# Two graph layers on eight cores: source columns through one transpose, side work of the value stage moved, another closing order, and the flag read ahead of the wait for the stores

## The diff under test

- The matmuls that made the source terms as rows are gone. Instead `sd` holds source and destination terms as two planes, the source plane (128 x 32) is transposed once per batch, split into high and low part in `src_rows` (64 x 128), and a head is spread by eight matmuls with one broadcast column of `pick` each, where there were two with `head_pick`.
- `bias_rows` and `twos` have 128 rows, where they had 33.
- In the value stage the `gated_low` operations, `check_adj` of the last two tiles and GpSimd's second subtraction for `cols_lo` stand in other places.
- In the closing order, head 2 is divided and added on VectorE behind the last mask.
- The wait for the stores stands behind the read of the flag.

```diff
-        bias_rows = sb("bias_rows", [33, D], F16)
-        twos = sb("twos", [33, P], F16)
+        bias_rows = sb("bias_rows", [P, D], F16)
+        twos = sb("twos", [P, P], F16)
...
-            sp.wait_ge(stored, (B - 1) * 32 + len(CLOSING_STORES) * 16)      # sync, end of the fast path
...
             # gpsimd, main
+                    if t == 7:
+                        prepare_next(1)
                     scale_rows(b, t)
...
                     if t == 7:
                         finish_last(1)
-                        prepare_next(1)
                 if closing(b):
-                    for h in range(H - 1):
+                    for h in range(H - 2):
                         divide(b, h)
-                        if h >= 1:
-                            add_relu(h - 1)
-                if closing(b):
-                    add_relu(H - 2)
+                        add_relu(h)
...
             # scalar, value stage
-                def rows_part(pair):
-                    act.wait_ge(rows_ready, b * PAIRS + pair + 1)
-                    nc.scalar.activation(src_rows[0:H, row_cut(pair)], row_ps(pair), ACT.Copy, scale=1 / SCALE).then_inc(rows_high, 1)
+                def high_rows():
+                    act.wait_ge(src_turned, b + 1)
+                    nc.scalar.activation(src_rows[0:NODE_ROWS], sd_turned, ACT.Copy).then_inc(rows_high, 1)
...
+                    if t == 2:
+                        check_adj(RT - 2)
                     if t < RT:
                         x1_part(t)
-                    if t == RT + 1:
-                        rows_part(PAIRS - 1)
                     if t >= 2:
                         take_values(t - 2)
-                    if t in (4, 6):
-                        check_adj(RT - 4 + t // 2)
-                    if t % 2 and 3 <= t < RT + 1:
-                        rows_part((t - 3) // 2)
+                    if closing(b) and t == 4:
+                        check_adj(RT - 1)
+                high_rows()
...
+                    if not closing(b) and n == 28:
+                        check_adj(RT - 1, x1_hi.rearrange('p t c q -> p (t c q)'))
...
             # tensor, value(t)
-                    for n, (cols, w, c) in enumerate(terms):
-                        last = nc.tensor.matmul(row_ps(t // 2)[:, t % 2 * P:(t % 2 + 1) * P], w[:, c, D:D + H], cols[:, t, c, :],
-                                                start=(n == 0), stop=(n == len(terms) - 1))
-                    if t % 2 == 1:
-                        last.then_inc(rows_ready, 1)
...
             # tensor, spread(h)
-                    for half in range(2):
-                        last = nc.tensor.matmul(ps[:, SRC_BANK + half, :], head_pick[:, h, :], src_rows[:, half * HN:(half + 1) * HN],
+                    for t in range(RT):
+                        last = nc.tensor.matmul(banks(SRC_BANK, 2)[:, t * P:(t + 1) * P],
+                                                pick[:, t * H + h:t * H + h + 1].to_broadcast([2 * NODE_ROWS, P]), src_rows[:],
                                                 start=True, stop=True)
...
                 fill(0, 4)
+                pe.wait_ge(sd_ready, (b + 1) * RT)
+                nc.tensor.transpose(sd_turned, sd[:, 0].rearrange("p t h -> p (t h)"), ident[:]).then_inc(src_turned, 1)
                 pe.wait_ge(peaks_ready, b + 1)
...
             # vector, value stage
                 split_x1(3)
-                split_rows(0)
                 split_x1(4)
                 finish_last(("normalise", RT // 2))
                 split_x1(5)
                 finish_last(("normalise", RT // 2 + 1))
+                split_x1(6)
                 prepare_next(0)
-                split_rows(1)
-                split_x1(6)
                 finish_last(("normalise", RT // 2 + 2))
                 split_x1(7)
+                prepare_next(6)
                 finish_last(("normalise", RT // 2 + 3))
-                split_rows(2)
...
-                split_rows(PAIRS - 1)
+                split_rows()
...
             # vector, the steps and the closing
-                    if h >= 1 and t == 5:
+                    if h >= 1 and t == 5 and not (closing(b) and h == H - 1):
                         invert(b, h - 1)
-                    if closing(b) and h >= 2 and t == 6:
-                        add_closing(h - 2)
+                    if closing(b) and h == 2 and t == 6:
+                        add_closing(0)
+                if closing(b):
+                    invert(b, H - 2)
+                    finish_closing(H - 2)
+                    add_closing(1)
...
+            def finish_closing(h):
+                own = closing_out[:, :, h, :]
+                dve.drain()
+                nc.vector.scalar_tensor_tensor(own, attended[:, :, h, 0:F], 0.0, x1_by_head[:, :, h, :], ALU.max, ALU.add)
+                dve.wait_ge(closing_grown, h + 1)
+                dve.drain()
+                nc.vector.scalar_tensor_tensor(own, closing_exp[:, :, h, :], 1.0, own, ALU.min, ALU.add)
...
             def close():
+                finish_closing(H - 1)
                 nc.vector.tensor_reduce(least[:], attended[:, :, :, F], AX_XY, ALU.min)
-                own = closing_out[:, :, H - 1, :]
-                add_closing(H - 2)
-                dve.wait_ge(closing_grown, H)
-                nc.vector.scalar_tensor_tensor(own, closing_exp[:, :, H - 1, :], 1.0, x1_by_head[:, :, H - 1, :], ALU.min, ALU.add)
...
         def when_flagged(eng, program):
             raw = eng.value_load(flag_sb[0:1, 0:1])
             with eng.If(raw > 0):
+                eng.wait_ge(fast_stored, stores_counted(B))
                 program(eng)
         @block.sync
         def _(sp):
             when_flagged(sp, sync_program)
+            sp.wait_ge(fast_stored, stores_counted(B))
```

More of the change, by code:

```diff
@@ L29, with stores_counted, fast_path @@
 NEG_INF = -1e9
-def fast_path(nc, x_tiles, xT_halves, adjT, adjT_halves, gates, bias, W, WT_tiles, a_tiles, a_src, out, flag_sb):
+CLOSING_STORES = 4
+def stores_counted(batches):
+    return (batches - 1) * 32 + CLOSING_STORES * 16
+def fast_path(nc, x_tiles, xT_halves, adjT, adjT_halves, gates, bias, W, WT_tiles, a_tiles, a_src, out, flag_sb, stored):
     B, _, RT, D = x_tiles.shape
@@ L107, in fast_path @@
         minus_one = sb("minus_one", [P, 1])
-        head_pick = sb("head_pick", [64, H, P], F16)
+        pick = sb("pick", [64, RT * H], F16)
         cols_hi = sb("cols_hi", [P, KT, N], F16)
@@ L138, in fast_path @@
         values = sb("values", [P, RT, H, F1])
-        sd = sb("sd", [P, RT, 2, H])
+        sd = sb("sd", [P, 2, RT, H])
         peaks_wide = sb("peaks_wide", [P, P])
@@ L155, in fast_path @@
         edge_rhs = sb("edge_rhs", [P, 2, RT, H, F1], F16)
-        src_rows = sb("src_rows", [64, N], F16)
+        src_rows = sb("src_rows", [2 * RT * H, P], F16)
         boosted = sb("boosted", [P, RT, F1])
@@ L215, in score_banks @@
             return banks(6 if t == 0 else 2 * ((t + 1) % 2), 2)
[L217 to L227, removed]
+        NODE_ROWS = RT * H
+        sd_turned = ps[0:NODE_ROWS, 2, 0:P]
+        CLOSING_STEP = RT // CLOSING_STORES
         SRC_BANK = 4
@@ L263, in fast_path @@
         adj_in = [sem(f"adj_in{n}") for n in range(RT)]
-        stored = sem("stored")
         out_free = sem("out_free")
@@ L300, in fast_path @@
         ones_set = sem("ones_set")
-        rows_ready = sem("rows_ready")
+        src_turned = sem("src_turned")
         values_ready = sem("values_ready")
@@ L434, in store_closing @@
             def store_closing():
-                for t0 in CLOSING_STORES:
+                for t0 in range(0, RT, CLOSING_STEP):
                     cut = slice(t0, t0 + CLOSING_STEP)
@@ L452, in _ @@
             nc.gpsimd.memset(ident_half[:], 0.0)
-            nc.gpsimd.memset(head_pick[:], 0.0)
             pool.drain()
@@ L458, in _ @@
             for part in range(2):
+                own = slice(NODE_ROWS * part, NODE_ROWS * (part + 1))
                 pool.drain()
-                block_of = head_pick[32 * part:32 * part + 32]
-                nc.gpsimd.affine_select(out=block_of, in_=block_of, compare_op=ALU.not_equal, fill=1.0,
-                                        base=0, pattern=[[-1, H], [0, P]], channel_multiplier=1)
+                nc.gpsimd.tensor_copy(pick[own], ident_half[own, own])
             pool.drain()
-            nc.gpsimd.memset(a_wide[:], 0.0)
-            nc.gpsimd.memset(src_rows[:], 0.0).then_inc(pool_consts, 1)
+            nc.gpsimd.memset(a_wide[:], 0.0).then_inc(pool_consts, 1)
             pool.wait_ge(consts_made, 1)
@@ L714, in check_x, with check_adj @@
                     act.drain()
-                def check_adj(t):
+                def check_adj(t, unused=unused):
                     if b == 0 and t >= 1:
@@ L778, in take_values @@
                     product = ps[:, 4 + t % 2, :]
-                    nc.scalar.activation(sd[:, t], product[:, D:DX].rearrange("p (s h) -> p s h", s=2), ACT.Copy, scale=1 / SCALE
```

(76 more changed lines are left out.)

## The program it belongs to

```python
# layer 0
e0 = leaky(einsum('bid,bjd->bij', x * a0, x))        # adj holds 0 and 1 only
alpha = sigmoid(where(adj == 1, e0, -big))
x = layernorm(x + einsum('bij,bjd->bid', alpha, x) + bias)
# layer 1: H = 4 heads of F = 64
Wh = (x @ W).reshape(B, N, H, F)
e_src, e_dst = einsum('bnhf,hf->bnh', Wh, a_src), einsum('bjhf,hf->bjh', Wh, a_dst)
e = leaky_relu(e_src[:, :, None] + e_dst[:, None])   # slope 0.2
alpha = softmax(where(adj > 0, e, -1e9), axis=2)
out = layernorm(x + elu(einsum('bijh,bjhf->bihf', alpha, Wh)))
```

## Baseline

| | before |
|---|---|
| median of 3 runs | 251.82 us |
| profiled execution, its own time | 251.89 us |
| its span (slowest core; the cores have 249.3 to 250.1) | 250.1 us |
| TensorE busy | 214.1 us (86%) |
| VectorE busy | 200.1 us (80%) |
| ScalarE busy | 186.1 us (74%) |
| GpSimd busy | 66.6 us (27%) |
| mean granted TensorE clock, by core | 0.961 to 0.971 |
| chain that ended last, by engine | PE 38%, DVE 22%, issue 12%, ACT 8% |

### One profiled run, no edit

The page is one execution under the profiler, slowest core; times in us unless marked ns, Lnnn a source line. Parts: engine busy times, 40 slices in busy tenths (PEclk is TensorE's granted clock), DMA queues, the critical chain, the costliest instruction groups (busy, mean ns, idle before and its releaser), DMA issues.

```text
span 250.1 us, 7413 instructions; the slowest of 8 cores (249.3 to 250.1 us)
## 1 busy us (share of the span) xinstructions
PE 214.1 (86%) x3052; PEld 178.3 (71%) x3052; DVE 200.1 (80%) x461; ACT 186.1 (74%) x287; POOL 66.6 (27%) x94
## 2 busy tenths in 40 slices
PE   8696999999998989997979879999999999798000
PEld 8354678886636989997867658777679999798000
DVE  2896689866679999999969599986699999986950
ACT  2779999773867998976699976858689999682130
POOL 6323354464000000000053785632000020506030
PEclk9998899999999999999999999999999999999755
DMA  5999204002994000000000000020200000000031
GB/s 119 285 307 312 75 4 143 30 0 85 275 301 184 3 3 3 3 3 3 5 3 0 0 3 0 3 85 0 86 3 4 3 3 3 3 4 3 0 130 45
DMA packets 7521, 15.75 MB, mean 63 GB/s; under 512 B 795, under 2 KB 3132, under 8 KB 7228
## 3 DMA queue, kind: packets, MB, share of 16 engines
q1 hardware_dynamic: 7340, 15.24, 19.8%
q10 hardware_dynamic: 144, 0.00, 0.0%
HBM read 13.15 MB, written 2.10 MB: 61 GB/s over the span
## 4 chain that ended last, share of the span: by engine, by line
PE 38%; DVE 22%; issue 12%; ACT 8%; DVEq 7%; POOL 4%; DMA 2%; ACTq 2%; POOLq 1%; SPq 0%
PE ps L1133 13%; PE ps L1018 8%; PE ps L1137 5%; PE ps L1052 4%; DVE weights L1433 4%; PE ps L978 3%; DMA x_cols<-in_xT_halves 2%; PE ps L1047 2%; DVEq L1318 2%; DVE weights L1428 1%; DVE gated_lo L1259 1%; ACT edge L672 1%; ACT alpha L823 1%; DVE edge_rhs L1460 1%; PE ps L1032 1%
## 5 line engine op out<-in xcount | busy, mean ns | idle before, releaser
L1133 PE MATMUL ps<-step_rhs,weights 128*128 128x130 f16 x1024 | 82.8, 219 | 4.8 <-DVE weights L1433 4.6
L1133 PEld LDWEIGHTS ps<-step_rhs,weights 128*128 128x128 f16 x1024 | 63.5, 97 | 6.9 <-DVE weights L1433 3.4
L1137 PE MATMUL ps<-edge_rhs,edge 128*128 128x65 f16 x768 | 67.2, 193 | 0.0
L823 ACT ACTIVATE alpha<-weights,dst_steep 128x1024 bf16<-128x1024 f32 x58 | 62.6, 1138 | 6.2 <-DVE weights L1433 5.4
L1137 PEld LDWEIGHTS ps<-edge_rhs,edge 128*128 128x128 f16 x768 | 58.9, 97 | 0.0
L1018 PE MATMUL ps<-x_parts,weights 128*128 128x256 f16 x384 | 45.3, 275 | 2.3 <-DVE x_rows L1316 2.3
L1018 PEld LDWEIGHTS ps<-x_parts,weights 128*128 128x128 f16 x384 | 37.3, 99 | 7.2 <-issue 2.6
L515 POOL TENSOR_TENSOR values<-alpha,values 128x896 f16<-128x896 f32 (+7 forms) x15 | 19.2, 1279 | 86.1 <-ACT alpha L660 72.0
L1433 DVE TENSOR_TENSOR weights<-alpha,edge 128x1024 f16<-128x1024 bf16 x58 | 39.4, 700 | 0.6 <-ACT alpha L823 0.6
L580 POOL TENSOR_TENSOR prod_full<-prod_full,inv_sum 128x512 f32<-128x512 f32 x4 | 5.3, 1335 | 49.9 <-DVE inv_sum L1557 49.9
L723 ACT ACTIVATE step_rhs<-adj_cols,minus_one 128x1024 f16<-128x1024 int32 x16 | 18.2, 1141 | 0.4
(11 more groups left out here) (194 smaller groups left out, 404.6 us busy)
## 6 DMA issues: line engine op xcount, KB each, us to landing
adj_cols<-in_adjT SPq DMA_DIRECT2D x9, 512.0 KB, 11.9
adj_cols<-in_adjT_halves SPq DMA_DIRECT2D x6, 512.0 KB, 13.2
x_cols<-in_xT_halves SPq DMA_DIRECT2D x4, 512.0 KB, 6.1
x_rows<-in_x_tiles SPq DMA_DIRECT2D x2, 1024.0 KB, 12.5
out<-prod_leak SPq DMA_DIRECT2D x2, 512.0 KB, 3.0
out<-x_rows SPq DMA_DIRECT2D x4, 256.0 KB, 2.5
adj_cols<-in_adjT_halves SPq DMA_DIRECT2D x2, 256.0 KB, 11.4
W_ext<-in_W SPq DMA_DIRECT2D x1, 256.0 KB, 14.4
```

The lines of the kernel that those rows point to most:

```text
L823: nc.scalar.activation(above[:, k % RING, :], src_all[:, h, :], ACT.Relu, bias=dst_steep[:, t, h:h + 1], scale=STEEP).then_inc(above_ready, 1)
L1133: last = nc.tensor.matmul(bank[:, at:at + 2 * F1], step[:, n % STEPS, own], step_rhs[:, part, j, h, :], start=(h >= 1 and i % 3 == 0 and j ...
L1137: last = nc.tensor.matmul(bank[:, at + F1:at + 2 * F1], edge[:, j, own], edge_rhs[:, part, j, h, :], start=False, stop=(j == RT - 1 and pa ...
```

## Timing with the edit

Faster: a run takes 3.8% less time than it did.

The changed kernel takes 242.44 us (median of 4 runs, 242.05 to 243.07) against 252.00 us of the kernel before beside it: the ratio is 0.9622, with a 95% interval of 0.9594 to 0.9649. That is 9.6 us less; 243.4 us was forecast, in a range of 241.3 to 246.2.

What follows compares the result with a forecast made beforehand. Three places were taken to lie on the path to the end: value stage, closing and end. 251.82 - 5.8 - 1.4 - 1.8 = 242.8 us, raised to 243.4 because some would not survive, range 241.3 to 246.2.

Steps and rivals of the forecast that it cites:

- 5.8 us there: Value stage: about 4.0 us less in the first batch and 2.6 in the second, with 0.4 us back per batch.
- held back 0.6 us: Whole kernel: some of the gain will not survive until the end, so 243.4 us was said instead of 242.8.
- About six times 0.43: Second batch's value stage: 2.6 us less, as each tile's six small source-row matmuls (0.43 us) go.
- ahead of the scaling, where VectorE is idle: First batch's value stage: GpSimd's 2.13 us subtraction moves off the 2.21 us last normalisation; some 1.8 us less.
- Bias with 128 rows streams the same columns: nothing.: Bias matmul: 128 rows stream the same columns, so no change in time.
- 0.4 us back per batch: Behind the last value: source columns pass a transpose, ScalarE copy and VectorE subtraction, with VectorE waiting; 0.4 us more per batch.
- fits under TensorE's last matmuls: Closing: head 2's work moves behind the last mask under TensorE's matmuls, one addition leaves the final chain; minus 1.4 us.
- 1.8 us less at the end, the wait for the stores overlapped: End: the flag is read before the 2.2 us wait for the last stores and overlaps it; minus 1.8 us.
- The strongest way to the other side: Source spread: eight weight loads don't overlap, some 1.7 us more each, 14 us back, 256.5 us; chance of slower 0.03.

## Review

### Why the prediction came out right, and which of its steps did not

The main cause is the value stage: it holds 6.8 of the 9.7 us between the two traces (12.12 to 7.73 us in the first batch, 11.36 to 8.94 in the second), and most of it is six small matmuls per tile, which had made the source terms a second time as 4 rows and are gone. With these put back into the new kernel, and nothing reading them, it took 248.5 instead of 242.44 us. The forecast put 5.8 us there, 1.4 in the closing and 1.8 at the end, and held back 0.6 us that nothing measured stands for. The direction, the stages and the time were right; several sizes were not, and that they came to the measured time is in part luck. The value stages gave 1.0 us more than forecast, the closing 0.5 and the end 0.3 less.

- **"About six times 0.43" us per batch for the small matmuls.** Right in kind; the sum was near by two errors against each other. A tile went from 1.43 us of TensorE time (0.22 transposes, 0.43 small, 0.78 values) to 0.90 (0.22 and 0.68). The values themselves lost 0.10 us, because they no longer follow matmuls with 4 weight columns: 0.53 us per tile. Eight tiles make 4.2 us, and in the second batch only 2.42 came (2.6 forecast), because TensorE now waits where it had not: twice 0.61 us for VectorE's half of the split of x1, the second time while ScalarE does a check of adj of 1.15 us. The prediction had neither the extra 0.10 us nor these waits. The first batch's value stage fell by 4.39 us (4.0 forecast), with the subtraction's share in it.
- **GpSimd's subtraction moved "ahead of the scaling, where VectorE is idle".** This failed. The last normalisation did fall from 2.21 to 0.41 us. But at the new place, from 53.83 us, VectorE was about to do W_lo, the low half-precision part of 16 columns of W, which took 2.03 us instead of 0.18, and the last sum was taken 0.6 us later. With the subtraction put back alone the normalisation took 2.21 us again, the value stage 1.8 us more and the sums 0.6 us less: the move is worth 1.2 us. On one core of eight the slow normalisation cost more: behind a TensorE wait of 1.89 us the granted clock fell to half, and the value stage took 11.21 instead of 9.54 us. The Trainium skill, SBUF — State Buffer, section "SBUF: two separate sides", says that VectorE and GpSimd share one pair of ports as "an exclusive lock, not a bandwidth split". The trace agrees: in both places VectorE's operation ends within 0.15 us of the end of GpSimd's 2.13 us one, whether it has 256 columns or 16. Not every operation was held: beside an earlier subtraction of GpSimd (from 50.85 to 52.98 us) VectorE took a sum in 0.42 us, its statistics in 0.43 and the moments in 0.18, as elsewhere, while the normalisation behind them took 0.83 instead of 0.38 us and ended 0.15 us after the subtraction.
- **The shares of the stage do not add.** The small matmuls alone bring back 3.57 us of the first batch's value stage and the subtraction alone 1.81, together 5.4, where both at once made only 4.39. While VectorE was held, TensorE could work off small matmuls: it stood 0.57 us behind the slow normalisation before, and 1.89 us where the subtraction alone was put back.
- **"Bias with 128 rows streams the same columns: nothing."** Wrong. From start to start, a bias matmul on 33 rows between matmuls on 128 cost 0.10 us on the way in and 0.10 on the way out, and the chain of the kernel before had it (0.21 us for a bias matmul of 256 columns, where a value matmul of 264 columns takes 0.11). With 128 rows alone in the old kernel the first batch's sums took 20.95 instead of 22.18 us, and the kernel 250.57 instead of 251.76. The Trainium skill, TensorEngine Tiling (Array Packing), section "Key Properties", says that changing the tiling mode drains TensorE; about 0.1 us at each change of rows fits that, though no row of the trace names the mode. In the new kernel the gain is eaten: 0.6 us by W_lo, and about 1.0 us by a drop of the granted clock in the second batch. With the bias back on 33 rows it took 242.67 us, no different.
- **"0.4 us back per batch" behind the last value, for the transpose, the copy and the subtraction.** Mis-sized. From the first operation on all terms to the first product of the attention it was 4.46 us before and 4.35 after in the first batch, 3.47 and 3.75 in the second. VectorE does stand 0.42 us waiting for ScalarE's copy, but the subtraction behind it is shorter (0.28 instead of 0.41 us): about 0.3 us went back. In the first batch a gap of 0.43 us in VectorE, which the profile puts down to no wait, disappeared and covered it.
- **Head 2's work "fits under TensorE's last matmuls".** It did not quite. The wait of 2.26 us for GpSimd and TensorE's gap of 0.91 us went, as forecast, but VectorE's queue behind the last mask ends 0.75 us after TensorE's last matmul, where it had been 0.24. The closing won 0.9 us, not 1.4. With the old order put back the wait (2.27 us) and the gap (0.91 us) returned, and the kernel took 243.64 us.
- **1.8 us less at the end, the wait for the stores overlapped.** The reading was right and the size a little high: from the cast of the flag to the end the median core went from 8.3 to 6.8 us, and with the wait in front again it took 8.15. SyncE still waits 0.6 us for the stores.
- **The strongest way to the other side** was eight matmuls per spread with weight loads that don't overlap, 1.7 us more each, a price for which the prediction names no row. It did not happen: the eight take 0.62 us together, where the two took 0.60.

Small matmuls and the moved subtraction are shown by runs in which they alone were undone, and so is the order of the closing and of the last wait, though for these two and for the subtraction the intervals of the times overlap with that of the new kernel, and the traces carry the sizes. Open is why the clock drops: near the second batch's first sums it goes with the 128 rows, but no run changed the clock's cause alone, and elsewhere it fell in kernels with 33 rows too. The two waits of TensorE in the second batch's value stage were read from the trace; no run took the check out of their way.

### What to carry to other kernels

Price a matmul of another shape in a stream by the starts around it, not by its own columns: a change of rows or weight columns costs its neighbours too, so a bias on 33 rows or a product of 4 columns is dearer than its streaming. Before an operation of GpSimd is moved beside VectorE, look for every operation of VectorE in the 2 us of the new place, the smallest too: one that is held is held until GpSimd's ends, whatever its size. When the busiest engine of a stage loses work, look for the wait that stands next: of 4.2 us taken from TensorE in the second batch 2.4 came out. And where one waits for the last stores, put in front of the wait what doesn't depend on them.

### What the runs showed of the hardware that was not expected

- The granted clock of TensorE fell to half (1.2 instead of 2.4 GHz) for a stretch near the second batch's first sums, in some cores and not in others of the same execution. In the profiled executions it did so in 28 of 48 cores of the six kernels whose bias has 128 rows, and in none of 16 of the two with 33. Before it fell TensorE was busy 1.54 of 3.5 us, waiting for the other engines; cores that kept the clock had 1.55, and the core with 33 rows shown above 1.65. It costs a core 1.0 us (sums of 20.89 against 19.91 us), and the slowest core sets the time. It also fell near 21 to 27 us, in 5 of 8 cores before the change and in 4 of 8 after, and once behind a TensorE wait of 1.89 us in the first batch's value stage, where it cost 1.7 us.
- An operation of VectorE on 16 columns took 2.03 us beside a GpSimd subtraction, nearly as long as one on 256 columns took (2.21 us). The take of a sum beside another such subtraction kept its 0.42 us.
- Eight weight loads of one broadcast column, each for 128 columns, were as fast as two loads for 512 columns: 0.62 against 0.60 us.
